# Softmax-free attention: sums over keys kept once per head and spread by TensorE

### What is the reference?

```
q = _feature_map(q, gamma, beta) * D ** (-0.5)
k = _feature_map(k, gamma, beta)
attn = jnp.einsum('bqhd,bkhd->bhqk', q, k) ** 2
attn = jnp.where(mask, attn, 0.0)
o = jnp.einsum('bhqk,bkhd->bqhd', attn, v)
z = jnp.sum(attn, axis=-1)
o = o / (jnp.swapaxes(z, 1, 2)[..., None] + EPS)
return o.reshape(b, t, H * D) @ Wo.T
```

### What was edited?

The product with ones becomes a product with one_col, a column of ones among zeros, slid by j, so that the four heads of a row group accumulate into rows 0 to 3 of their group in one block of 120 columns of bank 0. VectorE adds epsilon and inverts 128 x 120. TensorE then spreads each head's inverse over its 32 rows with 16 products, whose weights are a column of the identity broadcast 32 times, into bank 1; on TensorE they stand between the q and the k product of the next tile (in the last turn, between the two halves of the first shared-expert product). ScalarE copies bank 7 to oT, and VectorE multiplies oT with bank 1 in place. In VectorE's program the multiply follows beta for q, and token_norm moves ahead of it.

```diff
@@ -159,7 +159,7 @@
         qT = carve(0, KH * TILE).rearrange("p (c q) -> p c q", c=KH)
         qk = carve(0, 2 * HID)
         sq = carve(0, 2 * HID)
-        zi = sq[:, 0:KH * TILE]
+        z_now = sb("z_now", [P, TILE])[:, :]
         sums = sq[0:2, 0:HID]
         row_of = sq[0:2, HID:HID + 2 * P].rearrange("p (a n) -> p a n", a=2)
         head_mean = sq[:, HID + 2 * P:HID + 2 * P + KH * HEADS]
@@ -211,7 +211,7 @@
         warm = sb("warm", [P, 1])
         gb = sb("gb", [P, KI, 2])
         seen = sb("seen", [TILE, TILE])
-        ones = sb("ones", [TILE, D])
+        one_col = sb("one_col", [TILE, 2 * D - 1])
         st_x = sb("st_x", [TILE, 2, 6])
         st_h = sb("st_h", [TILE, 3, 6])
         mv = sb("mv", [TILE, 4, 2])
@@ -290,6 +290,8 @@
         s_ok = sem("s_ok")
         pv_mm = sem("pv_mm", 1)
         z_add = sem("z_add"); z_inv = sem("z_inv")
+        z_mm = sem("z_mm")
+        o_cp = sem("o_cp")
         o_ok = sem("o_ok", 2)
         o_mm = sem("o_mm", 1)
         r_add = sem("r_add")
@@ -692,6 +694,10 @@
                     nc.scalar.activation(att[0:TILE, g, :], score_bank[g][0:TILE, 0:4 * TILE],
                                          ACT.Square, scale=float(D) ** -0.5).then_inc(s_sq, 1)
 
+            def heads_taken(t):
+                done(act_, pv_mm, t)
+                nc.scalar.copy(oT.rearrange("p c q -> p (c q)"), bank[7][:, 0:4 * TILE]).then_inc(o_cp, 1)
+
             def x2_turned(t):
                 done(act_, x2_tp, t)
                 reusable(act_, lg_mm, t, 1)
@@ -718,6 +724,7 @@
                     logits_taken(t - 1)
                 if columns:
                     root(1, h_mv, h_sd, t + 2, eps_tok)
+                heads_taken(t)
                 if more:
                     qk_squared(t + 1)
                 if columns:
@@ -846,7 +853,9 @@
                 v.sem_inc(s, start[s.name])
             nc.vector.memset(eps_tok[:, :], EPS_TOK)
             nc.vector.memset(eps[:, :], EPS)
-            nc.vector.memset(ones[:, :], 1.0)
+            nc.vector.memset(one_col[:, 0:D - 1], 0.0)
+            nc.vector.memset(one_col[:, D:2 * D - 1], 0.0)
+            nc.vector.memset(one_col[:, D - 1:D], 1.0)
             nc.vector.memset(ones_b[:, :], 1.0).then_inc(consts_v, 1)
 
             def patch_stats(t):
@@ -925,14 +934,16 @@
             def divided(t):
 
                 done(v, pv_mm, t)
-                reusable(v, o_ok, t, 1)
-                nc.vector.tensor_scalar(zi, bank[0][:, 0:4 * TILE], EPS, None, ALU.add).then_inc(z_add, 1)
+                nc.vector.tensor_scalar(z_now, bank[0][:, 0:TILE], EPS, None, ALU.add).then_inc(z_add, 1)
                 done(v, z_add, t)
-                nc.vector.reciprocal(zi, zi).then_inc(z_inv, 1)
-                done(v, z_inv, t)
-                reusable(v, o_mm, t, 1)
-                nc.vector.tensor_tensor(oT.rearrange("p c q -> p (c q)"), bank[7][:, 0:4 * TILE], zi, ALU.mult)\
-                    .then_inc(o_ok, 1)
+                nc.vector.reciprocal(z_now, z_now).then_inc(z_inv, 1)
+
+            def heads_joined(t):
+
+                done(v, z_mm, t)
+                done(v, o_cp, t)
+                flat = oT.rearrange("p c q -> p (c q)")
+                nc.vector.tensor_tensor(flat, flat, bank[1][:, 0:4 * TILE], ALU.mult).then_inc(o_ok, 1)
 
             def with_beta(t, b):
 
@@ -1062,8 +1073,9 @@
                 if rows:
                     inverse(0, t + 3, x_sd, x_rs)
                 divided(t)
+                token_norm(t + 2)
                 with_beta(t + 1, 0)
-                token_norm(t + 2)
+                heads_joined(t)
                 with_beta(t + 1, 1)
                 a_stats(t + 2)
                 if route:
@@ -1080,8 +1092,9 @@
                 route_mask(t - 2)
                 route_list(t - 3)
                 divided(t)
+                with_beta(t + 1, 0)
+                heads_joined(t)
                 route_place(t - 2)
-                with_beta(t + 1, 0)
                 route_slots(t - 2)
                 with_beta(t + 1, 1)
                 columns_of(0)
@@ -1343,10 +1357,21 @@
                         rhs = att[0:TILE, j, b * TILE:(b + 1) * TILE]
                         pe.matmul(bank[7][D * b:D * b + D, cols], vv[0:TILE, h * D:(h + 1) * D], rhs,
                                   start=(j == 0), stop=True, skip_group_check=True, tile_position=(0, D * b))
-                        ins = pe.matmul(bank[0][D * b:D * b + D, cols], ones[:, :], rhs,
-                                        start=(j == 0), stop=True, skip_group_check=True,
+                        ins = pe.matmul(bank[0][D * b:D * b + D, 0:TILE], one_col[:, D - 1 - j:2 * D - 1 - j], rhs,
+                                        start=(j == 0), stop=(j == 3), skip_group_check=True,
                                         tile_position=(0, D * b))
                 ins.then_inc(pv_mm, 1)
+
+            def spread(t):
+
+                done(pe, z_inv, t)
+                for j in range(4):
+                    for b in range(P // D):
+                        row = D * b + j
+                        ins = pe.matmul(bank[1][D * b:D * b + D, j * TILE:(j + 1) * TILE],
+                                        ident[:, row:row + 1].to_broadcast([P, D]), z_now, start=True, stop=True,
+                                        skip_group_check=True, tile_position=(0, D * b))
+                ins.then_inc(z_mm, 1)
 
             def attention_out(t):
                 done(pe, o_ok, t)
@@ -1416,7 +1441,9 @@
                     gate_logits(t - 1)
                 part(6, KI)
                 heads_sums(t)
-                qkv(t + 1, (0, 1))
+                qkv(t + 1, (0,))
+                spread(t)
+                qkv(t + 1, (1,))
                 if route:
                     queue_places(t - 2)
                 if first:
@@ -1447,7 +1476,9 @@
                 heads_sums(t)
                 done(pe, s_sq, TILES * KH - 1)
                 pe.wait_ge(sw_in, 96)
-                s_gate_up(0, 0)
+                s_gate_up(0, 0, (0,))
+                spread(t)
+                s_gate_up(0, 0, (1,))
                 queue_places(t - 2)
                 attention_out(t)
                 slot_lists(t - 2)
```

### What does the profiler show before the change?

How to read it: one execution, slowest core, us unless ns; L and a number is a source line. 1 busy time by engine, 2 the same in 40 slices (tenths; PEclk the granted TensorE clock), 3 DMA queues, 4 the chain that set the end, 5 groups by cost and what they waited for, 6 DMA issues and landing times.

```text
span 792.2 us, 10654 instructions
## 1 busy us (share of the span) xinstructions
PE 655.5 (83%) x3508; PEld 324.0 (41%) x3508; DVE 266.4 (34%) x666; ACT 156.9 (20%) x313; POOL 139.5 (18%) x129
## 2 busy tenths in 40 slices
PE   5888999999989685999979879879979888878940
PEld 1334544544545542455335335334434434434410
DVE  1886486888585473111101101101101101101100
ACT  1122442342341341111111111111111111111110
POOL 1112201210201203132211121112112112111020
PEclk9998999999988797999999999999989999999985
DMA  9971641200210544999999999999999999999945
GB/s 292 316 275 44 234 123 50 76 25 25 94 55 1 192 162 120 359 303 320 347 310 309 334 331 313 331 322 328 339 306 326 324 332 350 317 313 338 307 74 99
DMA packets 61935, 186.48 MB, mean 235 GB/s; under 512 B 7084, under 2 KB 7212, under 8 KB 61268
## 3 DMA queue, kind: packets, MB, share of 16 engines
q1 hardware_dynamic: 51939, 162.00, 59.0%
q0 software_dynamic: 9968, 24.14, 14.2%
HBM read 169.20 MB, written 18.87 MB: 237 GB/s over the span
## 4 chain that ended last, share of the span: by engine, by line
DMA 48%; PE 27%; DVE 11%; issue 7%; ACT 4%; POOL 0%; SPq 0%; ACTq 0%; DVEq 0%; POOLq 0%
DMA ring<-in_w_down 18%; DMA ring<-in_w_gate 15%; DMA ring<-in_w_up 13%; PE bank L1245 8%; PE bank L1259 5%; PE bank L1511 4%; PE bank L1379 3%; PE bank L1532 2%; DVE st_h L868 2%; PE bank L1328 1%; DMA out<-work,list_out 1%; PE bank L1344 1%; DVE hvar L973 1%; PE bank L1346 1%; DVE work L979 1%
## 5 line engine op out<-in xcount | busy, mean ns | idle before, releaser
L1511 PE MATMUL bank<-ring,work 128*64 128x352 f32 x992 | 161.9, 471 | 36.2 <-DMA ring<-in_w_up 27.4
L1511 PEld LDWEIGHTS bank<-ring,work 128*64 128x64 f32 x992 | 78.6, 140 | 125.8 <-issue 90.4
L1245 PE MATMUL bank<-wmem,work 128*120 128x512 f32 x256 | 115.4, 606 | 2.5 <-DVE wmem L959 1.8
L1532 PE MATMUL bank<-ring,work 128*64 128x512 f32 x372 | 92.7, 635 | 23.2 <-DMA ring<-in_w_down 13.1
L595 POOL DMA_INDIRECT out<-work,list_out x32 | 50.9, 1592 | 317.2 <-ACT work L810 205.4
L1201 DVE COPY work<-bank 128x256 f32<-128x256 f32 x32 | 13.6, 425 | 276.5 <-PE bank L1519 276.5
L1379 PE MATMUL bank<-wmem,work 128*120 128x352 f32 x256 | 78.7, 460 | 0.0
L552 POOL TENSOR_TENSOR work<-work,seen 120x480 f32<-120x480 f32 x32 | 38.0, 1219 | 191.0 <-ACT work L692 191.0
L1245 PEld LDWEIGHTS bank<-wmem,work 128*120 128x120 f32 x256 | 46.3, 186 | 61.3 <-issue 58.6
L1259 PE MATMUL bank<-wmem,work 128*120 128x512 f32 x112 | 57.6, 647 | 1.0 <-DVE wmem L883 1.0
L1532 PEld LDWEIGHTS bank<-ring,work 128*64 128x64 f32 x372 | 27.5, 142 | 74.0 <-issue 74.0
(11 more groups left out here) (145 smaller groups left out, 599.6 us busy)
## 6 DMA issues: line engine op xcount, KB each, us to landing
ring<-in_w_gate SPq DMA_DIRECT2D x62, 704.0 KB, 7.3
ring<-in_w_up SPq DMA_DIRECT2D x62, 704.0 KB, 5.9
ring<-in_w_down SPq DMA_DIRECT2D x62, 512.0 KB, 5.6
ring<-in_w_down SPq DMA_DIRECT2D x31, 384.0 KB, 7.3
work<-in_x SPq DMA_DIRECT2D x8, 480.0 KB, 5.7
work<-in_x_cols SPq DMA_DIRECT2D x7, 480.0 KB, 3.6
wmem<-in_w_tok SPq DMA_DIRECT2D x4, 512.0 KB, 6.5
out<-ring POOLq DMA_DIRECT2D x4, 512.0 KB, 10.2
```

What stands on the lines that cost most here:

```text
L1245: ins = pe.matmul(b[0:TILE, 0:cols], of[:, c, :], w[:, c, :], start=(c == 0), stop=(c == n - 1))
L1511: ins = pe.matmul(bank[b][CAP * h:CAP * h + CAP, 0:I], xgT[i][:, c, CAP * h:CAP * h + CAP], w[h][:, c, :], start=(c == 0), stop=(c == KH - 1))
L1532: ins = pe.matmul(bank[4][CAP * h:CAP * h + CAP, :], hT[i][0:w, c, CAP * h:CAP * h + CAP], of, start=(c == 0), stop=(c == len(IC) - 1))
```

### What were the times without the change?

| what | value |
|---|---|
| median of 3 runs | 789.46 us (787.54 to 791.07) |
| the profiled execution's own time | 793.77 us |
| its span in the trace | 792.2 us |
| TensorE matmul busy | 655.5 us (83%) |
| VectorE busy | 266.4 us (34%) |
| ScalarE busy | 156.9 us (20%) |
| weighted values (line 1344) and sums over keys (line 1346) | 256 matmul records each, mean 311 and 304 ns, overlapping |
| reciprocal of 128 x 480 (line 931) | 8 x 3.153 us |
| first expert product (line 1511) | 309.35 us |

### Faster or slower?

Slower: a run takes 0.87% more time than it did.

The changed kernel takes 794.7 us (median of 14 runs, 790.21 to 800.18) where the kernel before takes 788.35 us (median of 14 runs, 783.55 to 796.06). The ratio is 1.0087, with a 95% interval of 1.0054 to 1.0119: it is slower by a little under 1%, some 4 to 9 us.

What follows compares the result with a forecast made beforehand. The prediction took TensorE to set the pace of a looped turn, with VectorE's saving hidden behind the q and k products. It summed 789.5 + 7.4 - 0.6 = 796.3 us and predicted 796 us, range 790.5 to 800 us.

Steps and rivals of the forecast that it cites:

- That TensorE sets the pace and VectorE's saving is worth nothing: Looped turn, q and k products: some 2.9 us saved on VectorE lies inside their 7.13 us, only lengthening its wait.
- The rival: Looped turn: VectorE's work before k really holds it; half a microsecond net gained per turn, near 785.5 us; chance faster 0.10.
- That the new work would not wait for VectorE: Between q and k: inverses ready near 186 us, q done near 187.96, so the 16 new products do not wait.
- The price of the products, 0.93 us a turn: Between q and k on TensorE: 16 added fp32 products delay k and all after by 0.93 us; eight turns, 7.4 us.
- The 0.6 us to be had back in the turn before last: Turn before last: beta for q no longer stands behind the queue places, which returns about 0.6 us.
- That the delay of the dense stage reaches the end in full: After the dense stage: expert products begin only then and weight transfers lead, so the delay should reach the end, 796.3 us.

### Why was the prediction right, and where its terms were off?

The main cause of the measured outcome, 794.7 us in place of 788.35: the 16 small products that spread the inverses stand on TensorE between the q and the k product, and TensorE is the engine that the dense stage waits for there. In the trace the way from the start of q to the end of k grew from 7.07 to 8.22 us in a looped turn. With the products taken out of the changed kernel it took 786.1 us, 0.9989 of the kernel before (interval 0.9954 to 1.0024); with nothing but the products put into the kernel before it took 794.4 us, 1.0104 of it (1.0028 to 1.018). Below, the dense stage is the time from the first score product to the first expert product, the expert stage is the time from there to the end, and "the products" are these 16.

- **That TensorE sets the pace and VectorE's saving is worth nothing.** Right. VectorE's busy time fell from 266.4 to 245.6 us, and its wait for the k product, ahead of adding beta, grew from 0.21 to 3.03 us: the saving became idle time. When a reciprocal of 128 x 480 was put back on VectorE in every turn, the kernel took 794.1 us, the same as the changed kernel. The rival, that VectorE really held the turn and half a microsecond net would be gained, falls with that run and with the change without its products: there VectorE kept its saving, which by the rival is worth half a microsecond beyond the 0.93 us of the products, some 11 us in 8 turns, and the time was at most 0.46% (3.6 us) shorter than that of the kernel before.
- **That the new work would not wait for VectorE.** Right. The inverses were forecast 1.6 us after the start of q and came after 1.41 us, while q occupies TensorE for 3.62 us.
- **The price of the products, 0.93 us a turn.** This term was mis-sized. Their own 0.96 us was close; but they also cut a run of 16 equal records in two, and q and k then take 3.62 + 3.64 = 7.26 us in place of 7.07. A turn grew by 1.15 us and the dense stage by 9.2 us against the changed kernel without them, where 7.4 us were forecast. At the cut, the first weight load of the spread began 0.77 us after the end of the load before it, where loads inside the q run follow each other after 0.25 us. The Trainium skill, TensorEngine Tiling (Array Packing), section Tiling Modes, Key Properties, says that changing the tiling mode drains the engine. The trace agrees in so far as the products of 32 columns cost 0.19 us beyond their own time when put among full-width ones, and doubling them, which adds no new change of width, cost only 0.8 to 0.9 us a turn. That a drain is the reason is not shown: ahead of full-width transposes, too, the first weight load comes after 0.74 us (198.45 us in the trace of the kernel before).
- **The 0.6 us to be had back in the turn before last.** Right in place, less in size, and not to be seen at the end. In the trace before, the time from VectorE's first operation on the queue places to its add of beta to k was 253.94 - 250.37 = 3.57 us; after, with the add of beta to q moved ahead, it was 260.46 - 257.36 = 3.10 us. That is 0.47 us. But the dense stage of the changed kernel without the products, which has the same new order, is 244.3 us, and a second trace of the kernel before has 244.2. It does not show there; single stretches of these two traces differ by nearly as much (the first 16 shared-expert products of the last turn took 5.35 us against 4.99).
- **That the delay of the dense stage reaches the end in full.** Not shown to the microsecond. The dense stage is 9.3 us longer than in the second trace of the kernel before, and the medians are 6.4 us apart; the interval of the ratio, 1.0054 to 1.0119, reaches from 4.3 to 9.4 us and so holds the full delay at its edge. The spans of these two traces do not settle it: the stretch ahead of the dense stage is 3.8 us longer in the changed kernel (63.66 us against 59.89), and its expert stage 5.2 us shorter (475.7 us against 480.9). The traces of the five other kernels have expert stages 4 to 11 us shorter than the two traces of the kernel before, for a reason that the runs did not find. Between kernels with and without the products the medians are 8.6 us apart for 9.2 us in the dense stage, and with the products made twice 6.2 us for 7.1 us: there most of the delay arrives.

So the forecast of 796 us came close partly by luck. Its terms gave the dense stage 6.8 us more where the traces show 9.3, and the way to the end, which differs by several microseconds between executions, left 6.4 us in the medians. The cause and the sign stand; the sum was closer than its terms.

### What carries over to other kernels?

Before work is moved from one engine to another, read which of them the other waits for at that place: VectorE waited for TensorE by only 0.2 us a turn, and yet the runs bore out that 2.6 us of its work saved a turn were worth nothing and 1 us added to TensorE was paid in full. Price small products put into a run of large ones by the whole stretch around them, here 1.15 us for 0.96 us of records, since the run that is cut grows too. And compare stages across more than one trace: here two profiled spans were 0.7 us apart while the stage that was changed had grown by 4.7 us, and by 9.3 us against a second trace of the kernel before.

### What was not expected of the hardware?

The same kernel's same group of four token products ran at a granted clock of 0.50 in one execution (3.56 us) and at 1.00 in another (1.98 us), after the same 1.78 us of idle time on TensorE ahead of the score products. The kernel with the reciprocal put back had two such groups (3.37 and 3.48 us), the changed kernel and the kernel without the products none. Such a group costs 1.4 to 1.7 us, more than the whole effect of the change in a turn, and it stands in different turns of different executions.

Another such stretch goes with the products. In the last turn TensorE idles some 2.4 us ahead of a group of eight shared-expert products. In the two traces of the kernel before and in that of the change without its products the group took 2.61 us; in all four kernels that make the products it took 3.94 to 4.30 us, and in the changed kernel the granted clock from 292.8 to 297.0 us was 0.59. First the changed kernel, then the kernel before (first trace):

```profile
292.80 4.30 PE L1404 MATMUL bank<-wmem,work 128*120 128x352 f32 x8
```

```profile
285.26 2.61 PE L1379 MATMUL bank<-wmem,work 128*120 128x352 f32 x8
```

Most of this is hidden by a wait of 1.23 us that follows in the kernel before: the way from the product ahead of the group to the transposes behind it took 4.27 us against 3.97. Why the clock falls there in these kernels is not shown.
